# Adding m onto y1 by an accumulating DMA, and an x1 addition moved next to m with half of Q on VectorE

### What does this kernel compute?

```python
def _gn(v, G=16, eps=1e-5):
    g = v.reshape(B_, G, C_ // G, H_, W_)
    ...
    return ((g - m) / jnp.sqrt(s + eps)).reshape(v.shape)

x = x + _L0_conv_ref(_gn(x), L0_conv_coeff_real, L0_conv_coeff_imag, L0_conv_proj)  # rfftn, 32x32 modes, irfftn
x = x + _L1_conv_ref(_gn(x), L1_conv_weight)   # 5x5, pad mode 'reflect'
```

### What does the change do?

Two things change. First, y1 = m + q is no longer added on VectorE (make_y1 is gone): GpSimd issues a DMA from y2, which holds m, into y1, which holds q, with accumulation by addition. y1 has two buffers now. The tile triple is gone: ScalarE writes the triple into y2's buffer, and m is formed in place there; so the triple waits until the y2 store of two chunks ago has landed. y2 waits for the accumulating DMA, since it overwrites m. SyncE stores y1 behind refills 9 and 10 in place of ahead of them. Second, the period's last x1 addition (pair 9) moves from the middle of VectorE's last third to its end, directly ahead of the next period's m; its border moves into ScalarE's next period, ahead of the triple; and the second half of the point Q is made by VectorE behind the point P, with GpSimd making the first half only. The same edits in the first chunk's code, and the declarations, are cut from the diff.

```diff
             e_ring = sb("e_ring", [P, RING, EW])
             point = sb("point", [P, PRODUCTS, 2, EW])
             split = sb("split", [P, PRODUCTS, 2, 2, EW], F16)
-            triple = sb("triple", [P, STRIPS * W])
             y0 = sb("y0", [P, STRIPS, W])
-            y1 = sb("y1", [P, STRIPS, W])
+            y1 = sb("y1", [P, 2, STRIPS, W])
             y2 = sb("y2", [P, 2, STRIPS, W])
             center = sb("center", [P, 2, len(CENTERED), 2, 2 * C], F16)
             HALF = Q // 2
...
                     return ring[:, a:a + 1]
                 return ring[:, a:b + 1:3] if b > a else ring[:, a::b - a]
 
+            def one(ring, ch, slot):
+                return ring[:, (CHUNK * (ch.um % 2) + slot) % RING]
+
             def point_of(ch, k):
                 t = point[:, k]
                 return t[:, 0:1] if short(ch) else t
...
 
             def wide(ch, t):
                 return t[0:2 * C] if short(ch) else t
+
+            def stored_of(ch):
+
+                h = ch.um % 2
+                return ch.b * (64 * ((CHUNKS - h) // 2)) + ch.i * 64 + (64 * (ch.um // 2) + 64)
+
+            def added_of(ch):
+                return (ch.b * (CHUNKS // 2) + ch.i + (ch.um // 2 + 1)) * 16
 
             def samples(eng, body):
 
...
                         store(y0, 0, v, last_y0 if short(v) else y0_stored)
 
                     def store_y1(v):
-                        sp.wait_ge(y1_done, count(v))
-                        store(y1, 1, v, last_y1 if short(v) else y1_stored)
+                        sp.wait_ge(y1_added[v.um % 2], added_of(v))
+                        store(y1[:, v.um % 2], 1, v, last_y1 if short(v) else y1_stored[v.um % 2])
 
                     def store_y2(v):
                         sp.wait_ge(y2_done, count(v, LAST) + 1)
...
 
                     def period(ch, with_rows, has_next):
                         v = before(ch)
-                        store_y1(v)
                         refill(ch, 9, has_next)
                         refill(ch, 10, has_next)
+                        store_y1(v)
                         store_y0(v)
                         refill(ch, 11, has_next)
                         if not short(v):
...
                         pool.wait_ge(e_ready, nth(pair(v, 1 if short(v) else 3)) + 1)
                         make(v, Z_, two(e_ring, v, 2), two(e_ring, v, 0))
 
+                    def add_m(v):
+                        pool.wait_ge(q_kept, count(v))
+                        pool.sem_inc(pool_waits, 1)
+                        pool.wait_ge(both_done, count(v))
+                        pool.sem_inc(pool_waits, 1)
+                        h = v.um % 2
+                        nc.gpsimd.dma_start(wide(v, y1[:, h]), wide(v, y2[:, h]), accum_op=ALU.add
+                                            ).then_inc(y1_added[h], 16)
+
                     def make_q(u):
                         pool.wait_ge(e_ready, nth(pair(u, 1 if short(u) else 3)) + 1)
-                        make(u, Q_, two(e_ring, u, 2), two(e_ring, u, 1))
+                        nc.gpsimd.tensor_tensor(point[:, Q_, 0], one(e_ring, u, 2), one(e_ring, u, 1), ALU.subtract
+                                                ).then_inc(pt_ready[Q_], 1)
 
                     def period(ch, with_rows, has_next):
                         v, u = before(ch), after(ch)
...
                         else:
                             pool.wait_ge(lo_ready[I_], count(v, LAST))
                         make_z(ch)
+                        add_m(v)
                         if has_next or not short(ch):
                             pool.wait_ge(e_ready, nth(pair(ch, 5) or pair(ch, 4)) + 1)
                             make_r(u)
...
 
                     def high(ch, k, before_it):
                         act.wait_ge(pt_ready[k], count(ch, LAST if k == I_ else CHUNKS))
+                        if k == Q_ and not short(ch):
+                            act.wait_ge(q_half, count(ch, LAST))
                         if before_it is not None:
                             act.wait_ge(conv_done[k], before_it)
                         nc.scalar.activation(half(ch, k, 0), point_of(ch, k), ACT.Copy,
                                              scale=cur[:, ch.par, GAIN:GAIN + 1]).then_inc(hi_ready[k], 1)
 
-                    def keep_triple(u, free):
+                    def keep_triple(u):
                         act.wait_ge(conv_done[R_], count(u))
-                        if free is not None:
-                            act.wait_ge(both_done, free)
-                        nc.scalar.activation(wide(u, triple[:]), wide(u, acc[u.um % 2][:]).rearrange("p s w -> p (s w)"),
+                        act.wait_ge(y2_stored[u.um % 2], stored_of(u))
+                        if u.um % 2:
+                            act.wait_ge(last_y1, u.b * 32 + 32)
+                        nc.scalar.activation(wide(u, y2[:, u.um % 2]).rearrange("p s w -> p (s w)"), wide(u, acc[u.um % 2][:]).rearrange("p s w -> p (s w)"),
                                              ACT.Identity, scale=wide(u, unscale[:, 1:2]),
                                              bias=wide(u, cur[:, u.par, SHIFT:SHIFT + 1])).then_inc(triple_kept, 1)
 
                     def keep_q(u):
                         act.wait_ge(conv_done[Q_], count(u))
-                        if fixed(u) and u.um == 0:
-                            if not isinstance(u.b, int) or u.b > 0:
-                                act.wait_ge(last_y1, u.b * 32)
-                        else:
-                            act.wait_ge(y1_stored, u.b * (64 * LAST) + u.i * 128 + 64 * u.um)
-                        nc.scalar.activation(wide(u, y1[:]).rearrange("p s w -> p (s w)"),
+                        act.wait_ge(y1_stored[u.um % 2], stored_of(u))
+                        if u.um % 2:
+                            act.wait_ge(last_y1, u.b * 32 + 32)
+                        nc.scalar.activation(wide(u, y1[:, u.um % 2]).rearrange("p s w -> p (s w)"),
                                              wide(u, acc[u.um % 2][:]).rearrange("p s w -> p (s w)"),
                                              ACT.Copy, scale=wide(u, unscale[:, 2:3])).then_inc(q_kept, 1)
 
...
                             source_high(ch.b + 2, ch.par)
                         if with_rows:
                             one_group(ch.b + 1, g, ch.um - 1)
-                        keep_triple(ch, count(v))
+                        maybe_border(ch, 6, has_next)
+                        keep_triple(ch)
                         keep_y0(v)
                         high(ch, Z_, count(v))
                         maybe_border(ch, 7, has_next)
...
                         if more:
                             high(u, R_, count(ch))
                         keep_q(ch)
-                        maybe_border(ch, 9, has_next)
                         if more:
                             high(u, Q_, count(ch))
                         if with_rows:
...
                         nc.vector.tensor_tensor(point_of(u, P_), two(e_ring, u, 2), two(e_ring, u, 1), ALU.add
                                                 ).then_inc(pt_ready[P_], 1)
 
+                    def make_half_q(u):
+                        nc.vector.tensor_tensor(point[:, Q_, 1], one(e_ring, u, 5), one(e_ring, u, 4), ALU.subtract
+                                                ).then_inc(q_half, 1)
+
                     def make_i(v):
                         nc.vector.tensor_tensor(point_of(v, I_), two(e_ring, v, 3), two(e_ring, v, 1), ALU.subtract
                                                 ).then_inc(pt_ready[I_], 1)
...
                     def make_m(v):
                         dve.wait_ge(conv_done[P_], count(v))
                         dve.wait_ge(triple_kept, count(v))
-                        h = v.um % 2
-                        dve.wait_ge(y2_stored[h], v.b * (64 * ((CHUNKS - h) // 2)) + v.i * 64 + (64 * (v.um // 2) + 64))
+                        y = wide(v, y2[:, v.um % 2]).rearrange("p s w -> p (s w)")
                         nc.vector.scalar_tensor_tensor(
-                            wide(v, y2[:, v.um % 2]).rearrange("p s w -> p (s w)"),
-                            wide(v, acc[v.um % 2][:]).rearrange("p s w -> p (s w)"), wide(v, unscale[:, 0:1]),
-                            wide(v, triple[:]), ALU.mult, ALU.add).then_inc(both_done, 1)
-
-                    def make_y1(v):
-                        dve.wait_ge(both_done, count(v))
-                        dve.wait_ge(q_kept, count(v))
-                        nc.vector.tensor_tensor(wide(v, y1[:]), wide(v, y2[:, v.um % 2]), wide(v, y1[:]), ALU.add
-                                                ).then_inc(y1_done, 1)
+                            y, wide(v, acc[v.um % 2][:]).rearrange("p s w -> p (s w)"), wide(v, unscale[:, 0:1]),
+                            y, ALU.mult, ALU.add).then_inc(both_done, 1)
 
                     def make_y2(v):
                         dve.wait_ge(conv_done[I_], count(v, LAST))
```

(32 more changed lines are left out.)

### Where does the old version spend its time?

One profiled execution on the slowest core, in us unless ns is written; L12 is line 12 of the kernel. 1 busy time (PEld: TensorE's weight loads), 2 busy tenths in 40 slices (PEclk: granted clock), 3 DMA queues, 4 the chain that ended last, 5 costly groups with the idle time before them and its releaser, 6 DMA issues.

```text
span 4607.1 us, 155634 instructions
## 1 busy us (share of the span) xinstructions
PE 4244.4 (92%) x60178; PEld 2318.3 (50%) x60178; DVE 4349.1 (94%) x4218; ACT 2127.9 (46%) x3574; POOL 1240.6 (27%) x534
## 2 busy tenths in 40 slices
PE   8999996389999999999999999999999999999998
PEld 3444444235555555455555554555555555555555
DVE  8999996789999999999999999999999999999998
ACT  1222221245555555555555545554555555555454
POOL 0000000033333333333333333333333333333332
PEclk9999995589999999999999999999999999999999
DMA  9899893246656665666566655665666656666665
GB/s 409 361 395 382 359 396 108 79 106 148 155 141 152 149 155 142 151 149 154 142 151 152 151 144 148 152 151 144 151 151 150 148 146 156 149 157 150 152 153 122
DMA packets 372648, 830.51 MB, mean 180 GB/s; under 512 B 70144, under 2 KB 71424, under 8 KB 339328
## 3 DMA queue, kind: packets, MB, share of 16 engines
q1 hardware_dynamic: 372352, 826.53, 63.4%
HBM read 554.66 MB, written 271.58 MB: 179 GB/s over the span
## 4 chain that ended last, share of the span: by engine, by line
DVE 30%; issue 16%; SPq 14%; POOL 7%; DMA 5%; PE 4%; ACT 3%; DVEq 0%; ACTq 0%; POOLq 0%
DVE e_ring L1363 10%; SPq L915 9%; POOL point L1004 7%; DVE x_ring L1348 7%; DMA x_ring<-x 5%; SPq L932 5%; DVE split L1377 4%; DVE y L1394 4%; PE acc L1055 3%; ACT split L1201 2%; DVE point L1368 2%; DVE y L1386 1%; DVE y_src L1308 1%; DVE y L1400 1%; PE area L1070 0%
## 5 line engine op out<-in xcount | busy, mean ns | idle before, releaser
L1055 PE MATMUL acc<-split,taps 64*64 64x512 f16 x43104 | 2595.8, 378 | 109.3 <-DVE y L1386 71.0
L1055 PEld LDWEIGHTS acc<-split,taps 64*64 64x64 f16 x43104 | 1444.6, 107 | 1174.0 <-issue 345.9
L1377 DVE SCALAR_TENSOR_TENSOR split<-point,cur,split 128x1032 f16<-128x1032 f32 (+1 forms) x872 | 1278.0, 1470 | 86.4 <-ACT split L1201 85.0
L1004 POOL TENSOR_TENSOR point<-e_ring 128x1032 f32<-128x1032 f32 (+1 forms) x352 | 826.6, 2349 | 1569.1 <-DVE split L1377 1560.0
L1201 ACT ACTIVATE split<-point,cur 128x1032 f16<-128x1032 f32 (+1 forms) x872 | 984.7, 1135 | 20.6 <-POOL point L1004 14.0
L1004 POOL TENSOR_TENSOR point<-x_ring 128x1032 f32<-128x1032 f32 (+1 forms) x176 | 412.7, 2345 | 1036.5 <-DVE e_ring L1363 838.6
L295 DVE BATCH_NORM_STATS2 bn<-x_pair 128x6 f32<-128x512 f32 x1024 | 620.0, 679 | 55.0 <-DMA x_pair<-x 26.5
L1348 DVE SCALAR_TENSOR_TENSOR x_ring<-area,cur,x_ring 128x1024 f32<-128x1024 f32 x520 | 648.5, 1272 | 13.0 <-PE area L1070 6.5
L1363 DVE SCALAR_TENSOR_TENSOR e_ring<-x_ring 128x2064 f32<-128x2064 f32 (+2 forms) x353 | 632.8, 1793 | 0.0
L1070 PE MATMUL area<-cols,staged 64*128 64x512 f32 x2080 | 546.3, 627 | 68.5 <-ACT staged L1186 64.4
L1194 ACT COPY x_ring<-x_ring 128x4 f32<-128x4 f32 x520 | 102.5, 197 | 1085.9 <-DVE x_ring L1348 1085.9
(11 more groups left out here) (134 smaller groups left out, 2121.1 us busy)
## 6 DMA issues: line engine op xcount, KB each, us to landing
x_ring<-x SPq DMA_DIRECT2D x2056, 128.0 KB, 2.7
x_pair<-x SPq DMA_DIRECT2D x128, 2048.0 KB, 13.5
result<-y SPq DMA_DIRECT2D x2048, 128.0 KB, 2.4
coeff_raw<-coeff_re SPq DMA_DIRECT2D x32, 128.0 KB, 2.8
coeff_raw<-coeff_im SPq DMA_DIRECT2D x32, 128.0 KB, 3.0
x_ring<-x SPq DMA_DIRECT2D x48, 64.0 KB, 2.4
modes_store<-modes_y SPq DMA_DIRECT2D x1, 2048.0 KB, 6.3
y_modes<-modes_store SPq DMA_DIRECT2D x8, 256.0 KB, 2.8
```

What stands on the lines that cost most here:

```text
L1004: nc.gpsimd.tensor_tensor(point_of(ch, k), a, b, ALU.subtract).then_inc(pt_ready[k], 1)
L1055: last = nc.tensor.matmul(bank[2 * C * c:2 * C * (c + 1), s], lhs, split[rows, k, g_part, c, a:a + W], start=first and a == 0 and n == 0, ...
L1377: nc.vector.scalar_tensor_tensor(half(ch, k, 1), point_of(ch, k), cur[:, ch.par, GAIN:GAIN + 1], half(ch, k, 0), ALU.mult, ALU.subtract).t ...
```

### How fast was the old version?

| what | before |
|---|---|
| time, median of three runs (lowest to highest) | 4619.22 us (4593.94 to 4622.11) |
| the profiled execution: its time, its span | 4608.92 us, 4607.1 us |
| starts of m (L1386) in two successive periods | 2620.62 us and 2641.34 us |
| VectorE (DVE) busy | 4349.1 us (94%) |
| TensorE (PE) busy | 4244.4 us (92%) |
| ScalarE (ACT) busy | 2127.9 us (46%) |
| GpSimd (POOL) busy | 1240.6 us (27%), none before the third stage |
| DMA | mean 180 GB/s, 63.4% of 16 engines' span |
| 128 KB store of the result (issue to landing) | 2.4 us, x2048 |
| 128 KB load into x_ring (issue to landing) | 2.7 us, x2056 |

### What happened to the run time?

New time over old: 1.073, so slower.

The changed kernel takes 4940.26 us (median of four runs, 4929.51 to 4978.38), the kernel before beside it 4612.23 us: a ratio of 1.073, 95% interval 1.066 to 1.080. It is 328 us slower, 1.9 us in each of the 176 periods.

A forecast was written before the change was run, and what follows sets the result against it. VectorE bounds the 20.8 us period; relieved by 1.6 to some 19.2 us, it leaves TensorE setting the pace at 20.35, 0.45 less, times 176: -80 us. Predicted 4540 us, 8 times in 10 between 4480 and 4650.

The forecast's parts named there:

- The relief of VectorE: Second layer, each period: VectorE loses 1.21 us (y1 addition), gains 0.69 (half of Q), loses 1.1: 1.6 us less.
- The larger term: VectorE's low part of P beside GpSimd's Z: moving the x1 addition lets Z end first, about 1.1 us less.
- TensorE as the next limit: Second layer: with VectorE at some 19.2 us, TensorE sets the pace, 19.85 us plus gaps, counted as 20.35 a period.
- what is given back: SyncE's one queue: y2's stores leave 3 us later less 1.6, land about 6 us into the next period; the triple waits.
- TensorE's lag behind VectorE: Before Q, which needs the triple: this lag was expected to absorb most of the triple's wait; no size given.
- the forecast 6: y2's stores, behind y1's in the queue, were to land about 6 us into the next period.
- The rival in the prediction: Accumulating DMA delays y1's stores, y2's and the triple; TensorE stalls before Q: 21.2 us, 4690 us; slower by over 1% 0.18.

### Why was the prediction wrong?

**The main cause.** The triple was put into y2's buffer, so it can't be written before the y2 store of two chunks ago has landed, and the same change put y1's stores ahead of y2's in SyncE's one queue, so that y2's leave some 3 us later. With both, ScalarE writes the triple 8.5 us after the start of m (at 2637.04, m at 2628.56) instead of 1.4, and TensorE stands before the product Q in every second period (11 of 22 looked at), for 3.27 us in the one shown and 3.7 in the mean. Shown by undoing it: with the triple in a tile of its own and all else as changed, the kernel took 4487 us against 4940. Shown also to need two parts: the moved x1 addition with half of Q on VectorE, and nothing else of the change, took 4538 us; with the triple in y2's buffer added to that it took 4542, with y1 stored later instead 4535, with both 4783. The accumulating DMA in place of VectorE's y1 addition made that wait worse, from 4783 to 4940 us; where the wait is absent it was a gain, of 48 us (4535 to 4487, both with the triple in its own tile and y1 stored late).

**The relief of VectorE was forecast right.** The sum was 1.6 us a period; VectorE is busy 1.57 us less. The larger term, the low part of P held up by GpSimd's Z, came as said: 2.45 us became 1.28 when the x1 addition separated them, and a kernel with only the moved x1 addition and half of Q on VectorE was 71 us faster (4538 against 4609), where 1.1 - 0.69 us over 176 periods is 72. The Trainium skill, page "SBUF — State Buffer", section "SBUF: two separate sides", has a rule that fits: a VectorE operation with two inputs in SBUF and a GpSimd operation that reads SBUF take a shared port pair as an exclusive lock, and the one that starts second waits for the first to end. The trace agrees: the low part reads point and split, both in SBUF, started 1.0 us behind Z and ended 1.1 us behind it (2.45 us in place of 1.28); the x1 addition reads one input from PSUM and took 1.28 us beside the same GpSimd operation.

**TensorE as the next limit was right in kind, and too pessimistic in size.** The prediction put the period at 20.35 us with TensorE setting the pace. Without the wait of the triple for the store (the triple in a tile of its own) it is 20.11 us in the trace, TensorE busy 492 us of 500, and the time 4487 us in place of the predicted 4540.

**The step that failed is the one on what is given back.** It said that the y2 stores would land about 6 us into the next period and that TensorE's lag behind VectorE would absorb most of it. The wait was seen, but neither size held, and the sum had no term for it:
- The stores landed 8.5 us into the period. They left when forecast: 1.48 us after the start of m, where 3 us later less the 1.6 gained gives 1.4. The first three were issued at the usual pace, and the fourth at 2632.42. From that issue to the triple the chain of waits has 4.59 us, where a store's median is 2.4 us: these 2.2 us are nearly all that the forecast 6 lacked. The accumulating DMA was issued 0.4 us after the first y2 store and takes 5.4 us to land, so the other three went out while it was in flight. Without that DMA the stretch from the first y2 issue to the triple was 4.77 us, with it 7.00. The Trainium skill, page "DMA: Bandwidth & Descriptors", section "Issuing engines are not separate DMA queues", says that transfers from different issuing engines interleave on the same 16 DMA engines; the 2.2 us agree with that.
- The lag absorbs only what lies before TensorE's Q. In the period shown TensorE was done with Z 6.56 us after the start of m (2635.12), and the triple takes 1.21 us with 0.14 behind it, so it had to start by 5.2: even the forecast 6 us would have been late. With a triple starting 4.5 us after m (triple in y2's buffer, y1 stored early) TensorE waited 0.28 us; at 8.5 us it waited 3.27. What is late there reaches the next m by two ways. ScalarE does its work in order, so the high half of Z came only at 2639.23, and VectorE waited 3.53 us for it; and TensorE's products Q and I came late, so that VectorE waited 1.99 us more before y2 (at 2646.65). Behind y2 VectorE's own work leads to the next m. The stalled period was 3.29 us longer than the one before it (24.15 against 20.86).

The granted clock adds to it. Before the stall it was 1.00, its level of 2.4 GHz; TensorE was idle for 3.27 us; from 2639 to 2641 it was 0.50, its level of 1.2 GHz, and the first 12 matmuls took 1.49 us where the same group takes 0.84. An estimate from the 500 us windows of the changed kernel and of the one with the triple in its own tile (TensorE busy 456.57 and 491.97 us), at 22.7 and 20.1 us a period: TensorE is idle 1.97 us a period instead of 0.32, and busy 20.7 us instead of 19.8 with the same work. So of the 2.6 us between them about 1.65 is waiting and about 0.95 the slower clock.

**The rival in the prediction had the right stall, with the wrong trigger and size.** It let the accumulating DMA delay y1's stores and with them y2's and the triple, for 21.2 us a period and 4690 us. y1's stores never waited for it: they were issued 0.47 us after the last load of refill 10 (2620.12 to 2620.59), and SyncE's only large wait was for the point R (98.5 us of 504). What the DMA did delay were the y2 stores beside it. The period was 22.7 us, 500/22. In the sum no term stood for a y2 landing beyond TensorE's slack, though the triple takes a dependency on the last item of a queue that issues for 17.3 us (4.55 + 6.47 + 2.05 + 4.22) of the period shown.

**What stays open.** That stalled and unstalled periods take turns (20.86 and 24.15 us) was read off the trace only. No run separates the late landing from the slower clock that follows it; the split above is an estimate. That the accumulating DMA slows the stores beside it is shown by their landing times and by leaving it out, but not whether on the DMA engines or in SyncE's queue.

### What carries over to other kernels?

When a tile is merged with another to save memory or an instruction, write down what each of them waited for: the early writer inherits the late one's release, here a DMA landing at the end of a queue in place of a VectorE operation. Then add up the queue in its new order up to that landing, with the busiest neighbour beside it, and compare it with the moment at which the full engine wants the data; 0.3 us beyond it showed no cost here (4542 against 4538 us), and 3.3 us in every second period is behind a kernel 10% longer (4940 against 4487 us). Two harmless parts can be a loss together, so a change of two parts is measured in its parts.

### What did the runs show of the hardware?

- An accumulating DMA of 512 KB from SBUF into SBUF costs GpSimd 0.87 us to issue and lands after 5.3 us (4.5 to 6.1) between 2500 and 3004 us of the changed kernel; with the triple in a tile of its own, where the DMA engines move 180 GB/s instead of 158, it lands after 6.0 us (5.0 to 6.7). Its load on the DMA engines was 10.2% of their time over the whole span.
- Beside it, 128 KB stores issued by SyncE landed after 4.6 us in the median instead of 2.4 (34 and 222 stores in that stretch of the changed kernel), and single issues took up to 1.9 us in place of 0.58. The kernel before has such issues too, up to 1.6 us, without that DMA, and stores that landed after up to 4.1 us.
- Half the width of a subtraction on GpSimd took 1.32 us against 2.40 for the whole; on VectorE half the width took 0.69 against 1.22 for the whole width of an addition.
